# Attention and gated FFN on eight cores: values projected two chunks ahead, transposes spread over slots, and loads reordered

**Profile.** How to read it: one execution, slowest core, us unless ns; L and a number is a source line. 1 busy time by engine, 2 the same in 40 slices (tenths; PEclk the granted TensorE clock), 3 DMA queues, 4 the chain that set the end, 5 groups by cost and what they waited for, 6 DMA issues and landing times.

```text
span 1437.2 us, 25333 instructions; the slowest of 8 cores (1427.6 to 1437.2 us)
## 1 busy us (share of the span) xinstructions
PE 1366.6 (95%) x8960; PEld 688.7 (48%) x8960; DVE 549.3 (38%) x960; ACT 388.3 (27%) x734; POOL 303.8 (21%) x481
## 2 busy tenths in 40 slices
PE   6669998999999999999999999999999999999996
PEld 4446665556644444444444444444444444444442
DVE  2547887788886222213112222221222222122122
ACT  2335565556663111111111111111111111111111
POOL 3226665666668100001000000100000000000000
PEclk9979999999999999999999999999999999999998
DMA  9977679877888912002001200300120030010011
GB/s 145 140 136 155 143 168 142 180 145 157 172 185 161 172 45 72 0 16 83 20 1 60 59 1 18 88 12 1 59 60 0 23 96 0 1 59 30 0 37 52
DMA packets 145897, 111.27 MB, mean 77 GB/s; under 512 B 109168, under 2 KB 109168, under 8 KB 145776
## 3 DMA queue, kind: packets, MB, share of 16 engines
q1 hardware_dynamic: 127776, 76.08, 20.9%
q0 software_dynamic: 18000, 33.56, 15.6%
HBM read 100.69 MB, written 33.55 MB: 93 GB/s over the span
## 4 chain that ended last, share of the span: by engine, by line
PE 86%; DVE 4%; SPq 3%; DMA 3%; issue 3%; ACT 1%; POOL 1%; DVEq 0%; POOLq 0%; ACTq 0%
PE S L434 23%; PE PR L390 22%; PE PR L403 22%; PE S L372 7%; PE PR L283 5%; SPq L807 2%; PE PR L274 2%; PE PR L295 1%; PE S L356 1%; PE PR L303 1%; DMA wupk<-wupk 1%; PE S L338 1%; SPq L819 1%; DVE Sc L609 1%; DVE st L655 1%
## 5 line engine op out<-in xcount | busy, mean ns | idle before, releaser
L403 PE MATMUL PR<-x1Tb,wu 128*128 128x512 bf16 x1536 | 362.9, 379 | 0.0
L390 PE MATMUL PR<-x1Tb,wg 128*128 128x512 bf16 x1536 | 362.9, 379 | 0.0
L434 PE MATMUL S<-wdn,h 128*128 128x512 bf16 x1536 | 332.8, 379 | 0.0
L682 DVE TENSOR_TENSOR h<-PR,sil 128x512 bf16<-128x512 f32 x192 | 132.8, 692 | 499.3 <-PE PR L403 499.2
L534 ACT ACTIVATE sil<-PR 128x512 bf16<-128x512 f32 x192 | 114.6, 597 | 571.8 <-PE PR L390 571.7
L434 PEld LDWEIGHTS S<-wdn,h 128*128 128x128 bf16 x1536 | 150.3, 98 | 181.2
L390 PEld LDWEIGHTS PR<-x1Tb,wg 128*128 128x128 bf16 x1536 | 150.2, 98 | 180.9
L403 PEld LDWEIGHTS PR<-x1Tb,wu 128*128 128x128 bf16 x1536 | 150.1, 98 | 181.0
L1025 POOL TENSOR_TENSOR vep<-mv,bias_sb 128x1 f32<-128x1 f32 x32 | 6.1, 189 | 912.8 <-DVE mv L793 912.8
L781 DVE SCALAR_TENSOR_TENSOR r<-S,x1k 128x512 f32<-128x512 f32 x64 | 44.3, 692 | 231.1 <-PE S L434 231.1
L283 PE MATMUL PR<-xT,wq 128*64 128x256 bf16 x2048 | 122.5, 275 | 0.4 <-issue 0.3
(11 more groups left out here) (58 smaller groups left out, 728.7 us busy)
## 6 DMA issues: line engine op xcount, KB each, us to landing
xk<-x SPq DMA_DIRECT2D x32, 512.0 KB, 5.0
y<-r SPq DMA_DIRECT2D x32, 512.0 KB, 2.7
xT<-xt POOLq DMA_DIRECT2D x32, 256.0 KB, 7.3
V<-v_s SPq DMA_DIRECT2D x32, 256.0 KB, 4.0
x_s<-x SPq DMA_DIRECT2D x32, 256.0 KB, 5.3
x1k<-x_s SPq DMA_DIRECT2D x32, 256.0 KB, 2.6
v_s<-vtok SPq DMA_DIRECT2D x240, 32.0 KB, 3.1
wg<-wg POOLq DMA_DIRECT2D x24, 256.0 KB, 5.9
```

What stands on the lines that cost most here:

```text
L390: mm = pe.matmul(PR[2 * n % 4][:, :], wg[:, m * 1024 + j * 128:m * 1024 + (j + 1) * 128], x[:, j * 512:(j + 1) * 512], start=(j == 0), sto ...
L403: mm = pe.matmul(PR[(2 * n + 1) % 4][:, :], wu[:, m * 1024 + j * 128:m * 1024 + (j + 1) * 128], x[:, j * 512:(j + 1) * 512], start=(j == 0 ...
L434: mm = pe.matmul(DB[n % 4], h[:, o:o + 128], wdn[:, k * 1024 + hf * 512:k * 1024 + (hf + 1) * 512], start=(j == 0), stop=(j == MT - 1))
L682: ve.tensor_tensor(h[:, o:o + 512], PR[(2 * n + 1) % 4][:, :], sil[n % 2][:, :], ALU.mult).then_inc(v_h, 1)
```

**Starting point.**

- Median of 3 runs: 1438.35 us (1436.52 to 1538.47)
- Profiled execution: 1438.86 us, span of its slowest core 1437.2 us
- TensorE matmuls: 1366.6 us busy, 95% of the span
- VectorE, ScalarE, GpSimd: 38%, 27%, 21%
- Chain that ended last: 86% TensorE, 4% VectorE, 3% SyncE's queue, 3% DMA

**Task.**

```
q  = x @ Wq + bq                       # 1024 -> 16 heads x 64
k, v = split((x @ Wdown + bdown) @ Wup + bup)     # latent of 256
q, k = rope(q), rope(k)
att = softmax(einsum('bthd,btgd->bthg', q, k) / 8)
a  = einsum('bthg,btgd->bthd', att, v) @ Wout + bout
x1 = layernorm(x + a)
h  = silu(x1 @ wg.T) * (x1 @ wu.T)     # 3072 wide, int weights / 127
y  = layernorm(x1 + h @ wdn.T)
```

**Change tried.** The values of chunks 0 and 1 are projected ahead of slot 0, in the middle of the first queries; after that each slot projects one chunk of values and slots 8 and 16 project two, so the lead is two chunks at first and four at the end. All values use vtok. In stages 1 to 7 ScalarE also evicts the queries' fourth pair of heads (a = 3) and the keys' seventh (a = 6). The eight transposing loads of stage 0 go out one per slot from slot 12 to 19, not all in slot 12. The loads of x's rows (xk) and of bout move from SyncE's queue to GpSimd's; wout is loaded ahead of slot 0 and not in slots 0 to 2; wupv and bvt come before the last four pieces of wq; wg's pieces start in slot 4 and end in slot 23, and were in slots 2 to 25.

```
 HALVES = [
+    (["lat0", "lat1"], ["q0", "v", "v"]),
+    (["q1", "v", "v"], ["q2", "q3"]),
+    (["q4", "k0", "k1"], ["v", "q5", "k2", "v", "k3"]),
+    (["q6", "k4", "k5"], ["k6", "q7", "k7", "v", "v"]),
 ]
+HEADS = (["lat0", "lat1"] + [f"k{a}" for a in range(8)] + [f"q{a}" for a in range(4)] + 4 * ["v"] +
+         [f"q{a}" for a in range(4, 8)])
+TWICE = (-1, 8, 16)
+VLAST = NCH - 5
+VSLOT = sorted(list(range(-1, VLAST + 1)) + list(TWICE))

 def slots():
     plan, n = {}, 0
     for i in range(-1, NCH):
+        chunks = [c for c in range(NCH) if VSLOT[c] == i]
         if i == -1:
-            first = [(0,) + u for u in HEADS]
-        elif i == 0:
-            first = [(0,) + u for u in VALUES[:4]] + [(1,) + u for u in HALVES[0][0]]
-            then = [(1, "q", 0, 0)]
-        elif i == 1:
-            first = [(1, "q", 1, 0)] + [(0,) + u for u in VALUES[4:]]
-            then = [(1,) + u for u in HALVES[1][1]]
...
+            first, then = HEADS, []
+        elif i <= VLAST:
+            first, then = HALVES[i % 4]
+            if len(chunks) == 2:
+                then = then + ["v", "v"]
+        else:
+            first, then = [], []
+        values = iter([(c // 4, "v", c % 4, b) for c in chunks for b in range(2)])
...
 def on_act(st, kind, a):
...
-    return (kind == "q" and a != 3) or (kind == "k" and a not in (3, 6))
+    return kind == "q" or (kind == "k" and a != 3)
...
-        def values_of(c):
-            return x1[c - 2] if c in (2, 3) else vtok[c % 2]
...
             # VectorE, eviction of values
-                        if c >= 4 and b == 0:
+                        if c >= 2 and b == 0:
                             ve.wait_ge(d_vs[(c - 2) % 4], 128 * ((c - 2) // 4 + 1))
-                        ve.tensor_tensor(values_of(c)[:, b * 512:(b + 1) * 512], PR[n % 4][:, :],
+                        ve.tensor_tensor(vtok[c % 2][:, b * 512:(b + 1) * 512], PR[n % 4][:, :],
                                          bvt[:, b * 512:(b + 1) * 512], ALU.add
                                          ).then_inc(v_pr, 1)
...
             # SyncE
-                values_out(0)
-                sp.dma_start(bout[:, :], bout_d[:, :]).then_inc(d_bo, 16)
+                values_out(-1)
+                values_in(0)
+                values_in(1)
                 for i in range(NCH + 4):
-                    if i < NCH:
+                    if 2 <= i < NCH:
                         values_in(i)
-                    if 0 <= i - 1 < NCH:
-                        c = i - 1
-                        if c >= 3:
-                            sp.wait_ge(g_x1, c - 2)
-                        sp.dma_start(xk[c % 3][:, :], x_d[c * 128:(c + 1) * 128, :]
-                                     ).then_inc(d_xk[c % 3], 16)
...
-                    if 0 < i < NCH:
+                    if i < NCH:
                         values_out(i)
                     if i == 12:
                         for b in range(2):
                             sp.wait_ge(d_x1[b], 32)
-                        turn(0)
+                    if 12 <= i < 20:
+                        turn(0, i - 12)
...
             # GpSimd, ahead of slot 0 (load_rows(c) loads xk[c % 3])
-                for m in range(8):
...
+                for m in range(4):
+                    load_queries(m)
+                gp.dma_start(wupv[:, :], wupv_d[:, :]).then_inc(d_wv, 16)
                 gp.dma_start(bvt[:, :], bv_d[:, :]).then_inc(d_bv, 16)
-                gp.dma_start(wupv[:, :], wupv_d[:, :]).then_inc(d_wv, 16)
+                for m in range(4, 8):
+                    load_queries(m)
                 for k in range(4):
                     load_x(1, k)
+                for k in range(8):
+                    load_out(k)
+                load_rows(0)
+                gp.dma_start(bout[:, :], bout_d[:, :]).then_inc(d_bo, 16)
+                load_rows(1)
+                load_rows(2)
...
             # GpSimd, slot i
                     subtract(i)
+                    if i >= 4:
+                        gp.wait_ge(g_x1, i - 3)
+                        load_rows(i - 1)
                     if i >= 2:
                         add_bias(i - 2)
-                    for k in range(3 * i, min(3 * i + 3, 8)):
-                        load_out(k)
-                    if 2 <= i < 26:
-                        m = i - 2
+                    for m in ([i - 4] if 4 <= i < 20 else [2 * i - 24, 2 * i - 23] if 20 <= i < 24
+                              else []):
                         gp.dma_start(wg[:, m * 1024:(m + 1) * 1024], ...
```

More of the change, by code:

```diff
@@ L48 @@
 HALVES = [
[6 rows of a table removed]
-]
-HEADS = ([("lat", 0, 0), ("lat", 1, 0)] + [("k", a, 0) for a in range(8)] +
-         [("q", a, 0) for a in range(8)])
-VALUES = [("v", a, b) for a in range(4) for b in range(2)]
+    (["lat0", "lat1"], ["q0", "v", "v"]),
+    (["q1", "v", "v"], ["q2", "q3"]),
+    (["q4", "k0", "k1"], ["v", "q5", "k2", "v", "k3"]),
+    (["q6", "k4", "k5"], ["k6", "q7", "k7", "v", "v"]),
+]
+HEADS = (["lat0", "lat1"] + [f"k{a}" for a in range(8)] + [f"q{a}" for a in range(4)] + 4 * ["v"] +
[3 more added lines that the diff above has]
+VSLOT = sorted(list(range(-1, VLAST + 1)) + list(TWICE))
 def slots():
@@ L66, in slots @@
     for i in range(-1, NCH):
-        st = i // 4 + 1
-        first, then = [], []
+        chunks = [c for c in range(NCH) if VSLOT[c] == i]
         if i == -1:
-            first = [(0,) + u for u in HEADS]
-        elif i == 0:
-            first = [(0,) + u for u in VALUES[:4]] + [(1,) + u for u in HALVES[0][0]]
-            then = [(1, "q", 0, 0)]
-        elif i == 1:
-            first = [(1, "q", 1, 0)] + [(0,) + u for u in VALUES[4:]]
-            then = [(1,) + u for u in HALVES[1][1]]
[L77 to L91, removed]
+            first, then = HEADS, []
[6 more added lines that the diff above has]
+        values = iter([(c // 4, "v", c % 4, b) for c in chunks for b in range(2)])
+        both = []
+        for u in first + then:
+            if u == "v":
+                both.append((n,) + next(values))
+            else:
+                both.append((n, i // 4 + 1, u[:-1], int(u[-1]), 0))
+            n += 1
+        plan[i] = both[:len(first)], both[len(first):]
     return plan
@@ L806, in values_out @@
                                 for t in range(2):
-                                    sp.dma_start(rows[b, t], values_of(c)[2 * b + t:128:8, :].rearrange(
+                                    sp.dma_start(rows[b, t], vtok[c % 2][2 * b + t:128:8, :].rearrange(
                                         "p (g d) -> p g d", d=64)).then_inc(d_vs[c % 4], 16)
@@ L814, in values_in, with turn @@
                     sp.dma_start(V[c % 2][:, :], v_s[c, :, :]).then_inc(d_v[c % 2], 16)
[L816 to L821, removed]
-                values_out(0)
-                sp.dma_start(bout[:, :], bout_d[:, :]).then_inc(d_bo, 16)
+                def turn(st, j):
+                    sp.dma_start(x1Tb[st % 2][:, j * 512:(j + 1) * 512],
+                                 x1_s[st * 512:(st + 1) * 512, j * 128:(j + 1) * 128],
+                                 transpose=True).then_inc(d_x1T[st % 2], 16)
+                values_out(-1)
+                values_in(0)
+                values_in(1)
                 for i in range(NCH + 4):
-                    if i < NCH:
+                    if 2 <= i < NCH:
                         values_in(i)
-                    if 0 <= i - 1 < NCH:
-                        c = i - 1
-                        if c >= 3:
-                            sp.wait_ge(g_x1, c - 2)
-                        sp.dma_start(xk[c % 3][:, :], x_d[c * 128:(c + 1) * 128, :]
-                                     ).then_inc(d_xk[c % 3], 16)
                     if 0 <= i - 4 < NCH:
@@ L863, in _ @@
                             sp.wait_ge(p_u, MT * st)
-                        turn(st + 1)
+                        for j in range(8):
+                            turn(st + 1, j)
                     residual_in(4 * st)
@@ L900, in _, with load_queries, load_rows @@
                 gp.dma_start(wupk[:, :], wupk_d[:, :]).then_inc(d_wk, 16)
-                for m in range(8):
+                def load_queries(m):
                     gp.dma_start(wq[:, m * 1024:(m + 1) * 1024], wq_d[:, m * 1024:(m + 1) * 1024]
                                  ).then_inc(d_wq[m], 16)
+                def load_rows(c):
+                    gp.dma_start(xk[c % 3][:, :], x_d[c * 128:(c + 1) * 128, :]
+                                 ).then_inc(d_xk[c % 3], 16)
+                for m in range(4):
+                    load_queries(m)
+                gp.dma_start(wupv[:, :], wupv_d[:, :]).then_inc(d_wv, 16)
                 gp.dma_start(bvt[:, :], bv_d[:, :]).then_inc(d_bv, 16)
-                gp.dma_start(wupv[:, :], wupv_d[:, :]).then_inc(d_wv, 16)
+                for m in range(4, 8):
+                    load_queries(m)
                 for k in range(4):
                     load_x(1, k)
```

(6 more changed lines are left out.)

**Effect.** Change in run time: -0.34%.

| | before | after |
|---|---|---|
| Median | 1438.35 us | 1431.74 us |
| Ratio to before | | 0.9966, 95% interval 0.9954 to 0.9979 |
| Spans of the eight cores, mean | 1431.4 us | 1427.7 us |
| Spans, shortest and longest | 1427.6 and 1437.2 us | 1426.5 and 1430.2 us |
| GpSimd busy | 303.8 us | 323.1 us |

What follows compares the result with a forecast made beforehand. The prediction took the values' round trip to set the pace from 40 to 112 us, and TensorE to bound the FFN. Its sum was 1438 - 17 (start) - 3 (later slots) = 1418 us, range 1406 to 1434 us.

Steps and rivals of the forecast that it cites:

- the start's term: Between 40 and 112 us: TensorE's idle time and lowered clock, 24 us, less 7 us taken off, gives 17 us gain.
- the later slots' term: Later slots: moving two evictions per stage to ScalarE and spreading the transposes saves 3 of 15 us of TensorE waits.
- The FFN keeps its time: In the FFN: bound by TensorE, so its time was to stay unchanged.
- The way to the other side: At a DMA-bound start, late weights and rows return the 18.5 us as other waits; later slots add a little: 1444 us.

**Why the prediction was right and wrong.**

The forecast was 1418 us, as 17 us less at the start and 3 us less in the later slots. The kernel took 1431.74 us against 1438.35 us. The direction was right. Two steps failed: the start's term was sized at twice what came, and the later slots' term has the wrong sign, because the plan was not followed to the wait for a value buffer behind each slot that projects two chunks. The measured time lies inside the stated range, 1406 to 1434 us, in part by luck: a gain at the kernel's end and the evening out of the cores, neither of them in the sum, made up for some of what was missed.

**The main cause of the measured time.** The change did move the start forward, by 8.5 us on the mean core: the scores of chunk 4 begin at 95.8 us, where they began at 104.3 us. It then lost 8.1 us of that in slots 8 to 11 and 16 to 19, above all because slots 8 and 16 project two chunks of values into two buffers: VectorE stands 5.26 us in slot 9 until the stores of chunk 10 have landed, and the softmax of the chunk stands behind it. With a third buffer and nothing else the kernel took 1423.98 us, 0.9889 of before where the change alone has 0.9966, and those stretches fell from 52.4 and 51.1 us to 48.8 and 48.5 us, 6.2 us together. The other 1.9 us are about what two chunks of values cost, 1.0 us of matmuls each (2.07 us for 8 of them in slot 8, 1.04 us for 4 in slot 9): they are projected in slots 8 and 16 and no longer ahead of slot 4. By this count, an estimate, up to 2 us of the start's gain is work that was only moved.

What was left as a gain came from two other parts. GpSimd's closing drain is 3.1 us shorter (9.62 against 6.52 us), which the rows' loads moved to its queue account for: moved alone they gave 6.36 us. And the cores agree better: the slowest core lies 5.8 us above the mean in the profile before and 2.5 us after. In the kernel before the eight transposing loads held SyncE's queue for 14.0 us on the slowest core, the rows behind them came late, GpSimd waited 8.6 us for them and TensorE 3.7 us; from chunk 12 to 16 that core took 50.4 us, and every core after takes 47.2 to 47.4 us. With the rows' loads alone moved, seven of the eight cores take that, and one, which waits for V behind the transposes, 54.8 us; so the spreading of the transposes is wanted too.

**The start: 17 us forecast, 8.5 us on the mean core.** The prediction counted the idle time and the lowered clock of TensorE from 60 to 100 us as 24 us and took 7 us off for the DMA traffic that stays. Right was that the values' round trip sets the pace there and that this traffic would keep part of the gain. Wrong was the size: about twice 7 us was lost. The loads of wout, the rows and bout, issued ahead of slot 0, run beside the values' 16 first stores, and on core 3 these hold SyncE for 36.1 us instead of 14.6 us; TensorE waits 9.4 us. With 15 of 16 columns of those loads left out the stores took 17.3 us, the wait was gone, and the scores of chunk 4 came at 83.3 us, 21 us ahead of before. With the same loads only paced over the slots, the next 16 stores took up to 23.7 us and the kernel 1438.2 us, 0.9991 of before. So what the start lost is mainly the price of the bytes that are loaded beside the stores, and the one other order that was run only made other stores late. The prediction had the row that pointed there, the DMA engines busy for 0.81 and 0.78 of the stretches from which it took the gain, and priced it too low.

The Trainium skill says in "DMA: Bandwidth & Descriptors", section "Queues, rings and completion order", that each DMA engine takes turns between the queues that have work, packet by packet. The traces agree so far as they can show it: the stores of SyncE's queue slow down from 0.9 to 2.3 us each, and do not stop, while GpSimd's queue brings the loads.

**The later slots: 3 us less forecast, 8.1 us more in slots 8 to 11 and 16 to 19.** The prediction saw that the shorter lead leaves the stores less room, but only at the start. It did not follow which buffer the eviction behind a doubled slot needs, which the diff gives. The move of two evictions per stage to ScalarE, to which I gave part of the 3 us, is worth nothing that shows: chunks 4 to 8 take 47.3 us after, and 47.2 us on an undisturbed core of before (core 3: 103.3 to 150.5 us).

**The transposes.** I gave them a share of the 3 us, sized from one core's list of waits, where they do not stand as a row of their own. The metric is the slowest core, and the burst hits cores unequally. With all eight back in slot 12 of the changed kernel, chunk 12 to 16 took 47.6 us on the least affected cores and 58.3 us on the worst, and the kernel 1442.37 us: 10.6 us more by the medians and about 7 us by the ratios to before, 1.0017 and 0.9966. That is what spreading them is worth in the changed kernel, where the burst delays V; in the kernel before it delayed the rows, and cost the slowest core 3.2 us from chunk 12 to 16.

**The FFN keeps its time.** TensorE's part did, as forecast: the whole gain of 3.1 us in the last stretch lies behind its last matmul, in the drain, and was not foreseen.

**The way to the other side.** For a slower kernel, 1444 us, I named rows so late that they hold GpSimd at its first bias addition, and values held up by a lead of only two chunks. The first did not happen: GpSimd's bias additions wait 0.7 us in all after, and 20.3 us before. The second did, in part: VectorE stands 20.7 us at the start until the stores have emptied a value buffer.

Chunks 20 to 31 take 1.4 us more after. In slot 28 (10.8 us against 10.0) the first matmul of the FFN waits 0.8 us for VectorE's eviction of values, a wait that before does not have; the rest is open.

**What to carry to other kernels.**

Where an engine in order evicts into a buffer that DMA must empty, follow each buffer through the plan: here a slot that produces twice as much needed one buffer more, or the eviction behind it stopped everything that the engine did next. At a start that is full of loads, count the bytes before reordering them; here loads moved against the stores only moved the wait. With the slowest of several cores as the metric, look at a burst on all cores: with the rows' loads alone moved, the eight transposes cost nothing that shows on seven cores from chunk 12 to 16, and 7.6 us on the eighth.

**What was not expected of the hardware.**

- GpSimd's last instruction, a drain, took 9.62 us in the kernel before and 6.36 to 6.52 us where 33 more loads had been issued from its queue (software queue: 18,000 packets before, 22,752 with them), equal on all eight cores, and the kernel's end waits for it. Why more loads shorten it is open.
- An issue on SyncE's queue is no fixed price: on core 3 the 16 first stores of 32 KB held it for 0.61 us at the median and 3.87 us at most in the kernel before, and for 1.77 and 7.06 us beside GpSimd's loads, and the issues behind them wait. Eight transposing loads in a row held that queue for 10.8 to 14.3 us in the kernel before, and for 13.5 to 16.7 us in the changed one.
- Around two waits of TensorE, 8.0 us together, the granted clock was 0.74 and 0.75 in two windows of 10 us, in the second of which it was busy for 9.92 us; the stretch became 11.0 us longer, 3 us more than the waits.
